# Comparing layer 0's weight tiles with the lower threshold on GpSimd instead of VectorE

### What does this kernel compute?

```python
def _ternary(w):
    scale = jnp.maximum(jnp.mean(jnp.abs(w)), 1e-08)
    return jnp.clip(jnp.round(w / scale), -1.0, 1.0)

xn = _layernorm(x, axis=-1)
h = gelu(xn @ _ternary(W1).T + b1)          # W1 [4096, 1024]
ffn = h @ _ternary(W2).T + b2               # W2 [1024, 4096]
x = x + gated_linear_attention(xn) + ffn
```

### What was edited?

For layer 0 GpSimd runs the first comparison, on its own queue between its load and store issues, and VectorE only the second instruction. GpSimd waits for the tile's load, for the thresholds, and for the `tern` instruction that used the same one of two `below` buffers; VectorE waits for GpSimd's comparison in place of the drain after its own. Layer 1's tiles are made as before.

```diff
@@ prep_scale_ve
-    v.drain()
+    v.drain().then_inc(S.v_th, 1)

@@ prep_tern
     ve.wait_ge(S.wl[s], val)
-    v.tensor_scalar(K.below[m % 2][:], K.wn[s][:], K.thn[:, c:c + 1], None, ALU.is_lt)
-    v.drain()
+    if L == 0:
+        ve.wait_ge(S.g_blw, m + 1)
+    else:
+        v.tensor_scalar(K.below[m % 2][:], K.wn[s][:], K.thn[:, c:c + 1], None, ALU.is_lt)
+        v.drain()
     ve.wait_ge(S.stg[m % 4], K.stg_base[m % 4] + 16 * (m // 4))
     v.scalar_tensor_tensor(K.tern[m % 4][:], ...).then_inc(S.p_tern, 1)

+def prep_below(K, m):
+    gp, S = K.gp, K.S
+    s, val = K.wl_val[(0, 64 + m)]
+    c = 0 if m < 32 else 1
+    gp.wait_ge(S.wl[s], val)
+    gp.wait_ge(S.v_th, 1)
+    gp.wait_ge(S.p_tern, m - 1)
+    K.nc.gpsimd.tensor_scalar(K.below[m % 2][:], K.wn[s][:], K.thn[:, c:c + 1], None,
+                              ALU.is_lt).then_inc(S.g_blw, 1)

@@ p1_gp
     for n in range(128):
         prep_load_wn(K, 0, n)
+        if n >= 66:
+            prep_below(K, n - 66)
         if n >= 67:
             prep_store(K, 0, n - 67)
-    for m in range(61, 64):
-        prep_store(K, 0, m)
+    for m in (62, 63):
+        prep_below(K, m)
+        prep_store(K, 0, m - 1)
+    prep_store(K, 0, 63)
```

More of the change, by code:

```diff
@@ L201, in emit_all @@
     S.p_tern = sem("prep_tern")
+    S.g_blw, S.v_th = sem("prep_below"), sem("thresholds")
     K.phase = 0
```

### What did one profiled run look like?

One profiled execution on the slowest core, in us unless ns is written; L12 is line 12 of the kernel. 1 busy time (PEld: TensorE's weight loads), 2 busy tenths in 40 slices (PEclk: granted clock), 3 DMA queues, 4 the chain that ended last, 5 costly groups with the idle time before them and its releaser, 6 DMA issues.

```text
span 4382.4 us, 71891 instructions; the slowest of 8 cores (4363.2 to 4382.4 us)
## 1 busy us (share of the span) xinstructions
PE 3996.5 (91%) x27246; PEld 1966.7 (45%) x27246; DVE 2385.0 (54%) x3175; ACT 1966.4 (45%) x2483; POOL 315.2 (7%) x457
## 2 busy tenths in 40 slices
PE   2988888799999999968999999999998789999999
PEld 1777667544444444433333333333333334444444
DVE  1566788512232554464565564465454487777774
ACT  1766444234333122205878876677884222222220
POOL 0101111111000110010000000000000101101110
PEclk9999789799999999979999999999999899999999
DMA  8544444485454444351000011210003501111111
GB/s 143 158 144 145 145 143 140 121 232 137 130 142 133 158 149 126 117 183 41 11 13 10 9 34 43 89 44 7 6 1 94 171 20 44 49 49 39 49 39 58
DMA packets 160646, 390.82 MB, mean 89 GB/s; under 512 B 24372, under 2 KB 41012, under 8 KB 159798
## 3 DMA queue, kind: packets, MB, share of 16 engines
q1 hardware_dynamic: 111078, 216.33, 15.8%
q0 software_dynamic: 49232, 169.90, 14.4%
HBM read 304.38 MB, written 109.05 MB: 94 GB/s over the span
## 4 chain that ended last, share of the span: by engine, by line
PE 80%; DVE 7%; DVEq 4%; DMA 3%; issue 2%; SPq 2%; ACT 1%; ACTq 0%
PE ps L909 10%; PE ps L867 9%; PE ps L1571 9%; PE ps L1615 9%; PE ps L462 8%; PE ps L1249 8%; PE ps L1227 7%; PE ps L1253 5%; PE ps L1282 5%; PE ps L902 3%; PE ps L1289 2%; DVE OD L1382 2%; DMA s_x<-xh_ 2%; PE ps L1303 2%; DVEq L707 1%
## 5 line engine op out<-in xcount | busy, mean ns | idle before, releaser
L1322 ACT ACTIVATE Pr_<-ps 128x1024 bf16<-128x1024 f32 x1024 | 1030.8, 1026 | 332.9 <-PE ps L1227 318.1
L867 PE MATMUL ps<-xnB,w1f 128*128 128x512 bf16 x2048 | 457.0, 381 | 24.9 <-DMA w1f<-s_w1t 17.3
L1634 ACT ACTIVATE hT<-z,b1c 128x512 bf16<-128x512 f32 x256 | 184.4, 722 | 631.9 <-DVE z L1674 631.8
L1249 PE MATMUL ps<-Pr_,vk 128*64 128x512 bf16 x2048 | 416.1, 402 | 49.1 <-DVE OD L1382 49.0
L1571 PE MATMUL ps<-q,u 128*128 128x512 bf16 x2048 | 449.4, 381 | 9.7 <-DVE z L1674 9.7
L1615 PE MATMUL ps<-u,hT 128*128 128x512 fp8e4 x2048 | 448.7, 380 | 0.0
L909 PE MATMUL ps<-w2f,hT 128*128 128x512 fp8e4 x2048 | 447.2, 379 | 0.0
L945 ACT ACTIVATE hT<-ps,b1c 128x512 bf16<-128x512 f32 x256 | 175.3, 687 | 560.0 <-PE ps L867 556.1
L1227 PE MATMUL ps<-qT_,kT_ 64*128 64x512 bf16 x2048 | 399.2, 386 | 2.0 <-ACT Pr_ L1322 1.0
L1253 PE MATMUL ps<-Pr_,onesb 128*64 128x512 bf16 x2048 | 393.1, 379 | 0.0
L1571 PEld LDWEIGHTS ps<-q,u 128*128 128x128 fp8e4 x2048 | 199.6, 98 | 259.3 <-issue 26.4
(11 more groups left out here) (176 smaller groups left out, 5311.5 us busy)
## 6 DMA issues: line engine op xcount, KB each, us to landing
wna<-L_ffn_W POOLq DMA_DIRECT2D x128, 512.0 KB, 4.4
wnb<-L_ffn_W POOLq DMA_DIRECT2D x128, 512.0 KB, 6.8
xt<-x_in SPq DMA_DIRECT2D x16, 1024.0 KB, 8.3
xr<-x_in SPq DMA_DIRECT2D x32, 512.0 KB, 4.5
s_x<-xr SPq DMA_DIRECT2D x32, 512.0 KB, 4.4
xh_<-s_x SPq DMA_DIRECT2D x64, 256.0 KB, 3.1
s_x<-xh_ SPq DMA_DIRECT2D x64, 256.0 KB, 3.3
x<-s_x SPq DMA_DIRECT2D x32, 512.0 KB, 4.1
```

What stands on the lines that cost most here:

```text
L867: mm = t.matmul(o, K.w1f[:, ft * D + j * P:ft * D + (j + 1) * P], xb[:, :, j, :], start=j == 0, stop=j == 7)
L1249: t.matmul(bank(K, 4)[par * 64:par * 64 + 64, :], p3_vk(K, u, kt, par), pr[:, par * 512:(par + 1) * 512], start=kt == 0, stop=kt == 15, sk ...
L1322: a.activation(K.Pr[i % NP][:], bank(K, 2 * (i % 2), 2), AF.Exp, bias=-14.0, scale=0.125).then_inc(S.a_ex, 1)
```

### How long did it take before?

| what | us |
|---|---|
| three runs | 4387.67, 4801.43, 4887.63 |
| profiled execution, its own time | 4383.61 |
| its span, slowest core (cores 4363.2 to 4382.4) | 4382.4 |
| TensorE matmuls busy in the span | 3996.5 (91%) |
| VectorE busy | 2385.0 (54%) |
| ScalarE busy | 1966.4 (45%) |
| GpSimd busy | 315.2 (7%) |
| first and last start of the 64 `tern` instructions of phase 1 | 433.5, 821.1 |

### What was predicted before the run?

The prediction took rounds of about 49 us to be bound by VectorE during the gates, then TensorE. Saving 14 us against contention of 22 (half bound) gave +8; it forecast 4,390 us beside 4,387.67, range 4,360 to 4,425.

### What happened to the run time?

The kernel needs nearly the same time, 0.36% more.

| what | before | after |
|---|---|---|
| lowest of nine runs, us | 4376.24 | 4398.09 |
| median of nine runs, us | 4453.19 | 4599.00 |
| ratio of the times, 95% interval | | 1.0036, 1.0019 to 1.0053 |

The kernel became 0.36% slower: about 16 us of 4,388 us, within 2% but clear of the noise.

What follows compares the result with a forecast made beforehand.

Steps and rivals of the forecast that it cites:

- the wait: VectorE's tiles start 3 to 7 us after the previous one, GpSimd's result some 3.3 us after it: wait small.
- The bound of GpSimd's comparison: GpSimd's added comparison takes at most 2.74 us, the time of a two-operand addition of the same shape.
- Contention: Rival: VectorE's scan and two-operand sums behind gate-step tiles wait while GpSimd reads; 16 places, up to 44 us; chance six in ten.
- The gain: Two comparisons ahead of TensorE's restart in each of eight rounds leave VectorE's path: 16 x 0.88 = 14 us saved.
- no change beyond 2%: Whole kernel: time stays within 2% of the lowest run's 4,387.67 us, at 4,390 us; chance 0.93.
- the contention case of the forecast: VectorE's gate steps held for half the 2.74 us bound at 16 places: 22 - 14 = +8 us net.

### Why was the prediction wrong, and where it was right?

- **The main cause.** The move itself gains; the place of GpSimd's comparison loses more. (The ratios are to the kernel before, timed beside each run.) With the comparison on neither engine the kernel took 0.9954 of its time before, about 20 us less. With GpSimd comparing and nobody waiting for it, it took 0.9981; with the wait, the change as made, 1.0036. So GpSimd's presence costs about 12 us and VectorE's wait for it about 24 us: -20 + 12 + 24 = +16 us. These are steps from one run to the next, so they have to add up to the measured 0.36%; the 12 us alone lies within the noise of its two runs and rests on VectorE's lengthened small sums, 14.6 us. What shows that these two costs are the cause, and not the slower engine as such: with GpSimd's comparison queued ahead of the load and three of a round's eight held until VectorE turns to instructions with one SBUF input, all work being done, the kernel took 0.9950 (0.9928 to 0.9972). A round near 640 us tells the same: 48.5 us before, 50.1 as changed, 47.4 with nobody waiting, 45.5 with the start placed.
- **The step that failed** is the wait, which was put at next to nothing: GpSimd's result should come some 3.3 us after the tile before and VectorE's tiles start 3 to 7 us after it, "so the wait for GpSimd is small". The trace has 4.1 us from the end of one tile to the start of the next through GpSimd: 0.49 us until it starts to issue, a load issue of 0.53, the comparison of 2.85, and the hand-overs. The loop through GpSimd so takes 5.43 us from tile to tile, and four of a round's tiles started 4.4 to 5.0 us after the one before; each of these is late, by up to some 2 us, and the waits of the stretch added up to 55.2 us. About 24 us of that reached the time; the rest took the place of other waits: from 440 to 840 us VectorE stands idle for 104 us where it does not wait for GpSimd and for 109 us where it does. The wait of a round's last tile delays the statistics that the next gates need.
- **The bound of GpSimd's comparison** was meant from above, 2.74 us by the addition of two tensors. It measured 2.88 us in the mean: one operand less did not make it shorter.
- **Contention** was given six chances in ten and came. It was put at 22 us, half of 16 x 2.74; it measured 14.6 us by the lengthened sums (0.638 for 0.166 us, 31 of them, in the run where nobody waits; 0.629 in the changed kernel). The Trainium skill, "SBUF — State Buffer", section "Who interferes with whom", has VectorE instructions with two SBUF inputs contend with a GpSimd instruction that reads SBUF, and the traces agree. That page, section "SBUF: two separate sides", has the loser blocked for the whole instruction, and there the measurement differs, as far as GpSimd's recorded spans go: an instruction that starts near the start of a 2.85 us comparison is held some 0.6 to 1.5 us, and those that start 1.07 us or more after it are not held.
- **The gain** was put at 14 us, two comparisons in each round; it measured 20 us (10 to 31 by its interval).
- **The time.** 4,390 us was forecast as no change, in a range of 4,360 to 4,425 us; the lowest run is 4398.09 us, inside it, and no change beyond 2% was right. But the loss that is clear of noise, 0.36%, was not forecast. That the contention case of the forecast, 22 - 14 = +8, has the sign of the measured +16 is in part luck: it left out the wait, the largest of the measured terms, and put contention too high.

A reordering alone shows how the two costs trade: with the comparison ahead of the load, VectorE's waits fell to 0.7 us, yet the kernel stayed at 1.0036, because its comparisons then began beside longer instructions of the gates (3.35 us lost in a round for 1.78), and TensorE stood idle behind them and came back at a clock of 0.50. How much of this is the clock and how much the stall was not separated; over 440 to 840 us its clock was 0.90, no lower than in the kernel before (0.85 to 0.91 over its cores).

### What carries over to other kernels?

Before work is moved to an idle engine, follow one unit of it around the loop: what in that engine's queue stands ahead of it, and what has to end before that may go. Put it ahead of whatever waits for the consumer. Then look at what VectorE does in the first microsecond or two after GpSimd starts, and choose a start that meets instructions with one SBUF input; with the same comparisons the kernel lost 0.36% or gained 0.5% by their order and start alone.

### What did the runs show of the hardware?

- A four-column sum of VectorE with two SBUF inputs took 0.17 us alone, and 0.8 to 1.7 us where a GpSimd comparison began near it; the scaling took 1.86 instead of 0.69 us. Within the same comparison, 1.07 us after its start, the next instruction with two SBUF inputs took 0.15 us. Just ahead of the recorded start it goes either way: with the comparison ahead of the load, a sum that began 0.51 us earlier took 1.66 us in one place (652.24) and 0.17 us in another (643.63). Why stays open.
- GpSimd's comparison of 128x1024 float32 with a threshold for each partition took 2.85 us (2.88 in the mean), VectorE's 0.746 us.
- The granted clock of the slowest core in 440 to 840 us was 0.86 before and 0.91 after, so the loss is no loss of clock in that stretch as a whole:

```profile
440.00:840.00 400.00, 340.43 (x3511) 280.07 (x3509) 321.42 (x465) 167.33 (x280) 64.96 (x121) 0.86 0.45 134
```

```profile
440.00:840.00 400.00, 320.89 (x3449) 268.00 (x3446) 291.36 (x403) 167.25 (x279) 246.08 (x187) 0.91 0.40 134
```

These are the windows of the kernel before and of the changed one, in this order (busy us of PE, PEld, DVE, ACT and POOL with their counts, then the clock). TensorE has 20 us less busy time in the second, but that goes with the higher clock: core 5 of the kernel before ran at 0.91 too and was busy for 325 us:

```profile
440.00:840.00 400.00, 325.27 (x3558) 272.17 (x3557) 324.42 (x470) 168.40 (x282) 69.92 (x130) 0.91 0.45 137
```

Beside that core the changed kernel's TensorE is busy 4 us less, and it has 3449 matmuls on record in the stretch against 3558.
